# Three part products of the second block's logits in one matmul over 96 rows, keys and outputs by way of DRAM, values a tile per step

**Profile.** One profiled execution on the slowest core, in us unless ns is written; L12 is line 12 of the kernel. 1 busy time (PEld: TensorE's weight loads), 2 busy tenths in 40 slices (PEclk: granted clock), 3 DMA queues, 4 the chain that ended last, 5 costly groups with the idle time before them and its releaser, 6 DMA issues.

```text
span 2291.0 us, 37139 instructions
## 1 busy us (share of the span) xinstructions
PE 2196.2 (96%) x12724; PEld 2136.2 (93%) x12724; DVE 1608.1 (70%) x3636; ACT 1185.6 (52%) x2834; POOL 945.7 (41%) x903
## 2 busy tenths in 40 slices
PE   7999999999999999999999999998999899888899
PEld 5999999999999999999999999998999788877899
DVE  5777788777777877677787777777574775567453
ACT  4555555555556555455655555565333665466232
POOL 4314444242443514335252333424898222312487
PEclk8999999999999999999999999999999999999999
DMA  3646445554655546456454655545434221111243
GB/s 134 135 88 145 101 115 101 123 124 82 150 107 113 125 88 138 104 119 129 96 120 85 149 108 109 136 81 84 152 107 123 60 69 55 53 33 30 61 127 110
DMA packets 137494, 238.69 MB, mean 104 GB/s; under 512 B 32992, under 2 KB 75104, under 8 KB 137312
## 3 DMA queue, kind: packets, MB, share of 16 engines
q1 hardware_dynamic: 137312, 236.32, 45.2%
HBM read 214.96 MB, written 4.92 MB: 96 GB/s over the span
## 4 chain that ended last, share of the span: by engine, by line
PE 85%; DVE 6%; ACT 2%; DMA 2%; POOL 2%; issue 2%; SPq 1%; POOLq 0%; DVEq 0%; ACTq 0%
PE bank L777 80%; PE bank L865 3%; PE bank L1054 1%; DMA ctxN_raw<-in_ctx 1%; DVE hT L1427 1%; DVE ln_c L1481 1%; DVE lnb L1474 1%; POOL mring L699 1%; DVE prob L1597 1%; DVE part L1431 1%; POOL ln_c L753 1%; ACT qs L1181 0%; POOL mring L697 0%; DVE pT L1431 0%; DVE xT L1437 0%
## 5 line engine op out<-in xcount | busy, mean ns | idle before, releaser
L777 PE MATMUL bank<-ctxT,kring 128*128 128x362 f32 x3456 | 626.1, 329 | 1.1 <-DVE ctxT L1431 1.1
L697 POOL TENSOR_SCALAR mring<-stage 128x512 fp32r<-128x512 f32 x325 | 231.3, 712 | 905.8 <-PE bank L777 774.4
L777 PEld LDWEIGHTS bank<-ctxT,kring 128*128 128x128 f32 x3456 | 583.5, 189 | 3.6 <-issue 1.4
L777 PE MATMUL bank<-pT,ctxN 128*128 128x400 f32 (+1 forms) x2304 | 470.0, 351 | 0.6 <-DVE U L1431 0.4
L699 POOL TENSOR_TENSOR mring<-stage,mring 128x512 fp32r<-128x512 f32 x325 | 443.3, 1364 | 27.1
L777 PEld LDWEIGHTS bank<-pT,ctxN 128*128 128x128 f32 (+1 forms) x2304 | 407.1, 189 | 2.4 <-issue 1.2
L777 PE MATMUL bank<-hT,mring 128*128 128x400 f32 x1608 | 321.0, 349 | 12.2 <-DVE hT L1427 9.8
L777 PEld LDWEIGHTS bank<-hT,mring 128*128 128x128 f32 x1608 | 297.1, 191 | 16.0 <-issue 14.2
L777 PE MATMUL bank<-U,mring 128*128 128x400 f32 x1536 | 303.3, 348 | 8.1 <-issue 6.3
L777 PEld LDWEIGHTS bank<-U,mring 128*128 128x128 f32 x1536 | 275.3, 188 | 10.3 <-issue 7.9
L1181 ACT ACTIVATE kT<-bank,cols 128x361 fp32r<-128x361 f32 (+1 forms) x288 | 160.6, 558 | 209.4 <-PE bank L777 209.4
(11 more groups left out here) (102 smaller groups left out, 2996.0 us busy)
## 6 DMA issues: line engine op xcount, KB each, us to landing
ctxT_raw<-in_ctx SPq DMA_DIRECT2D x72, 724.0 KB, 7.2
ctxN_raw<-in_ctx SPq DMA_DIRECT2D x256, 192.0 KB, 3.6
stage<-in_wk SPq DMA_DIRECT2D x64, 256.0 KB, 4.3
stage<-in_wq SPq DMA_DIRECT2D x64, 256.0 KB, 5.6
stage<-in_wv SPq DMA_DIRECT2D x64, 256.0 KB, 4.0
stage<-in_wo SPq DMA_DIRECT2D x64, 256.0 KB, 2.7
stage<-in_fa SPq DMA_DIRECT2D x64, 256.0 KB, 2.6
stage<-in_fb SPq DMA_DIRECT2D x64, 256.0 KB, 2.6
```

What stands on the lines that cost most here:

```text
L697: nc.gpsimd.tensor_scalar(hi, src, 1.0, 1.0, ALU.mult, ALU.mult).then_inc(S.w_hi, 1)
L777: mm = pe.matmul(dst, parts_l[a], parts_r[b], start=first and k == 0, stop=last and k == len(order) - 1)
```

**Timings so far.**

- time, median of 3: 2298.16 us (2291.82 to 2299.42)
- profiled execution: 2292.78 us, span 2291.0 us
- busy: TensorE, VectorE, ScalarE, GpSimd: 2196.2, 1608.1, 1185.6, 945.7 us
- chain that ended last: TensorE 85%, VectorE 6%, ScalarE 2%, DMA 2%

**Reference program.**

```python
# block 0, for ctx twice: 16 heads of 128, 361 keys and one learned key
q = LN(x) @ wq + bq;  k = ctx @ wk + bk;  v = ctx @ wv + bv
x = x + softmax(q k^T / sqrt(128)) v @ wo + bo
x = x + gelu(LN(x) @ w_fc1 + b1) @ w_fc2 + b2
# block 1 (the "second block"): D = 512, H = 16, HD = 32
q = (layer_norm(x) @ q_w + q_b).reshape(B, 100, 16, 32)
k = (ctx @ k_w + k_b).reshape(B, 361, 16, 32);  v likewise
scores = einsum('bhqd,bhkd->bhqk', q, k) / sqrt(32)
attn = softmax(where(mask, scores, finfo.min))
x = x + einsum('bhqk,bhkd->bhqd', attn, v) @ cproj_w + cproj_b
x = x + gelu_tanh(layer_norm(x) @ fc_w + fc_b) @ proj_w + proj_b
```

**Patch.** The logit product's three parts are laid on one contraction: q3 holds the high, low and high parts of a head's query in 3 x 32 rows, k3 the high, high and low parts of its keys, so that one matmul over 96 rows gives the sum. Keys go from kT to DRAM in one transfer and come back in three, head outputs go out in one and back in four. Keys are made three steps ahead (AHEAD), value sums follow two steps behind (BEHIND), values are made one tile of 12 matmuls in each of three steps out of four. The key weights are loaded and split during the first feed-forward; the second feed-forward has part and gtmp buffers of its own, and three of its first tiles are made ahead of the last projection. The norms' matmuls and the second half's queries use bank 1.

```diff
     for j in range(4):
         add(T_MLP[0] + NF - 1 + j // 2, "1q", j)
-        add(303, "1k", j)
-        add(T_ATT1 + 10 + j, "1c", 0, j)
-        add(T_ATT1 + 29, "1c", 1, j)
+        add(T_ATT1 + 14, "1c", 0, j)
+        add(T_ATT1 + 30, "1c", 1, j)
...
-        q_masked = sb("q_masked", [P, 2, HG, 2, 4 * LQ], F32R, place["U"])
+        q3 = sb("q3", [3 * HD1, 2, HG, 4 * LQ], F32R, place["U"])
+        k3 = sb("k3", [3 * HD1, 2, HG, LT], F32R, place["U"], 12800)
...
-        V1_BANK = [5, 1, 6]
-        T1_BANK, A1_BANK = [4, 7], 6
+        K1_BANK, X1_BANK, A1_BANK = 0, 1, 6
+        T1_BANK = [4, 7]
...
-        APPLIED = [[], [], [0, 1, 2], []]
-        S_CPROJ, CPROJ = NS // 2 + 3, [[], [0], [1, 2, 3], []]
-        S_Q1 = 9
-        CPROJ_BANK = [[5, 0, 5, 0], [5, 6, 2, 3]]
+        VALUES1 = [[], [], [0, 1], [2, 3]]
+        AHEAD, BEHIND = 3, 2
+        S_CPROJ = NS // 2 + BEHIND + 1
+        S_Q1 = 10
+        CPROJ_BANK = [[1, 1, 1, 1], [5, 6, 2, 3]]
+        PARTS3 = [(0, 0, 0), (1, 0, 1), (2, 1, 0)]
+
+        def ln_bank(li):
+            return bank[X1_BANK if li in (7, 8) else M_BANK][:, 0:ROWS]
+
+        def q1_bank(Q):
+            return bank[Q % 2 if Q < 4 else X1_BANK][:, 0:ROWS]
+
+        def v1_bank(b, t):
+            return bank[[5, 6, 1][t] if b == 0 else 5]
+
+        def v1_tile(s):
+
+            b, t = divmod(s + 2, 4)
+            return (b, t) if t < TC and 1 <= b < BATCH else None
...
-                    sp.wait_ge(S.qz_ready, 2)
+                    sp.wait_ge(S.o_mm, DC * GN)
                 else:
                     sp.wait_ge(S.s1_mm, HEADS * (b - 1))
-                for i in range(HG):
-                    r = slice(i * HD1, (i + 1) * HD1)
-                    sp.dma_start(f32(q_masked[r, b % 2, i]), q_dram[b, r].rearrange("p s j n -> p s (j n)"))\
+                for k, q_part, _ in PARTS3:
+                    sp.dma_start(f32(q3[k * HD1:(k + 1) * HD1, b % 2]),
+                                 q_dram[b, :, q_part].rearrange("(i r) j n -> r i (j n)", i=HG))\
                         .then_inc(S.qm_in[b % 2], 16)
 
+            def save_k(s):
+                sp.wait_ge(S.k1_lo, s + 1)
+                sp.dma_start(k_dram[s], f32(kT[:, s % 2])).then_inc(S.k1_out[s % 2], 16)
+
+            def load_k(s):
+
+                sp.wait_ge(S.k1_out[s % 2], 16 * (s // 2 + 1))
+                if s >= 2:
+                    sp.wait_ge(S.s1_mm, HG * (s - 2) + HG)
+                else:
+                    sp.wait_ge(S.o_mm, DC * GN)
+                for k, _, k_part in PARTS3:
+                    sp.dma_start(f32(k3[k * HD1:(k + 1) * HD1, s % 2]),
+                                 k_dram[s, :, k_part].rearrange("(i r) n -> r i n", i=HG)).then_inc(S.k3_in[s % 2], 16)
+
             def save_heads(t):
+                sp.wait_ge(S.y_lo, t + 1)
+                sp.dma_start(y_dram[t], f32(heads_out[:])).then_inc(S.y_out, 16)
+
+            def load_heads(t):
 
                 b, j = divmod(t, 4)
-                sp.wait_ge(S.y_lo, t + 1)
+                sp.wait_ge(S.y_out, 16 * (t + 1))
+                if b >= NB:
+                    sp.wait_ge(S.c_mm, DC)
                 for i in range(HG):
                     r, a = slice(i * HD1, (i + 1) * HD1), j * ROWS + b % NB * LQ
-                    sp.dma_start(f32(attnT[r, :, a:a + LQ]), f32(heads_out[r, :, i * LQ:(i + 1) * LQ]))\
-                        .then_inc(S.at_in, 16)
+                    sp.dma_start(f32(attnT[r, :, a:a + LQ]), y_dram[t, r, :, i * LQ:(i + 1) * LQ]).then_inc(S.at_in, 16)
...
             load_q(1)
-            for s in range(NS + 3):
-                load_jobs(jobs_due(T_ATT1 + s - 1) + STAGE)
-                if s % 4 == 0 and s // 4 + 1 in range(2, BATCH):
-                    load_ctxT(4 * GN + s // 4 + 1)
+            save_k(0)
+            save_k(1)
+            load_k(0)
+            for s in range(NS + BEHIND):
+                if s >= BEHIND + 1:
+                    save_heads(s - BEHIND - 1)
+                if s + 1 < NS:
+                    load_k(s + 1)
+                if s + AHEAD - 1 < NS:
+                    save_k(s + AHEAD - 1)
                 if s % 4 == 1 and s // 4 + 2 < BATCH:
+                    load_ctxT(4 * GN + s // 4 + 2)
+                if s % 4 == 2 and s // 4 + 2 < BATCH:
                     load_mask(s // 4 + 2)
                 if s - 1 - S_Q1 in range(4):
                     save_q(4 + s - 1 - S_Q1)
-                if s % 4 == 1 and s // 4 + 1 in range(2, BATCH):
+                if s % 4 == 3 and s // 4 + 1 in range(2, BATCH):
                     load_q(s // 4 + 1)
-                if s >= 4:
-                    save_heads(s - 4)
+                if s >= BEHIND + 1:
+                    load_heads(s - BEHIND - 1)
+                load_jobs(jobs_due(T_ATT1 + s - 1) + STAGE)
             save_heads(NS - 1)
+            load_heads(NS - 1)
...
-            def values1(b):
-                if b == 0:
-                    pe.wait_ge(S.v1w_hi, 4)
-                    pe.wait_ge(S.v1w_lo, 4)
+            def values1(b, t, chunks):
                 i = 4 * GN + b
-                pe.wait_ge(S.cT_hi, 2 * i + 2)
-                pe.wait_ge(S.cT_lo, 2 * i + 2)
-                for t in range(TC):
-                    if t == 0 and b:
-                        pe.wait_ge(S.v1_lo, TC * (b - 1) + 1)
-                        if b in (1, 7):
-                            pe.wait_ge(S.ln_std, 8 if b == 1 else 9)
-                        elif b in (3, 4):
-                            pe.wait_ge(S.q1_lo, 4 + b)
-                        elif b == 5:
-                            pe.wait_ge(S.c_add, 3)
-                        elif b == 6:
-                            pe.wait_ge(S.ln_cent, 9 * DC)
-                    elif t == 2 and b:
-                        pe.wait_ge(S.y_lo, 4 * b - 3)
+                if chunks[0] == 0:
+                    if b == 0 and t == 0:
+                        pe.wait_ge(S.v1w_hi, 4)
+                        pe.wait_ge(S.v1w_lo, 4)
+                        pe.wait_ge(S.ln_cent, DC * 7)
+                    elif b == 0 and t == 2:
+                        pe.wait_ge(S.q1_lo, 4)
                     elif b:
-                        pe.wait_ge(S.k1_lo, 4 * b)
-                    elif t == 1:
-                        pe.wait_ge(S.q1_lo, 4)
-                    for c in range(DC):
-                        mm = split_mms(bank[V1_BANK[t]][0:TK[t], :], ctxT_c(i, c, t * P, t * P + TK[t]),
-                                       two(w1[:, c]), c == 0, c == DC - 1)
+                        pe.wait_ge(S.v1_lo, TC * b + t)
+                    pe.wait_ge(S.cT_hi, 2 * i + 2)
+                    pe.wait_ge(S.cT_lo, 2 * i + 2)
+                for c in chunks:
+                    mm = split_mms(v1_bank(b, t)[0:TK[t], :], ctxT_c(i, c, t * P, t * P + TK[t]),
+                                   two(w1[:, c]), c == 0, c == DC - 1)
+                if c == DC - 1:
                     mm.then_inc(S.v1_mm, 1)
 
             def keys1(s, chunks):
                 b, j = divmod(s, 4)
+                i = 4 * GN + b
                 if chunks[0] == 0:
                     if b == 0:
-                        tile_ready(("1k", j))
-                    if s < 2:
-                        pe.wait_ge(S.q1_lo, 3 + s)
+                        pe.wait_ge(S.k1w_hi, j + 1)
+                        pe.wait_ge(S.k1w_lo, j + 1)
+                    if j == 0:
+                        pe.wait_ge(S.cT_hi, 2 * i + 2)
+                        pe.wait_ge(S.cT_lo, 2 * i + 2)
+                    if s == 0:
+                        pe.wait_ge(S.q1_lo, 3)
                     else:
-                        pe.wait_ge(S.k1_lo, s - 1)
-                    if j == 1:
-                        pe.wait_ge(S.v1_lo, b * TC + 2)
-                    if s == S_CPROJ + 1:
-                        pe.wait_ge(S.c_add, DC)
+                        pe.wait_ge(S.k1_lo, s)
                 for c in chunks:
-                    mm = split_mms(bank[s % 2][:, 0:LT], w_cols(("1k", j), c), ctxT_c(4 * GN + b, c),
-                                   c == 0, c == DC - 1)
+                    w = [kring[:, j, p_, c * P:(c + 1) * P] for p_ in range(2)]
+                    mm = split_mms(bank[K1_BANK][:, 0:LT], w, ctxT_c(i, c), c == 0, c == DC - 1)
                 if c == DC - 1:
                     mm.then_inc(S.k1_mm, 1)
 
             def logits1(u):
+
                 s, i = divmod(u, HG)
                 b, j = divmod(s, 4)
                 if i == 0:
-                    pe.wait_ge(S.k1_hi, s + 1)
-                    pe.wait_ge(S.k1_lo, s + 1)
+                    pe.wait_ge(S.k3_in[s % 2], 16 * 3 * (s // 2 + 1))
                 if u % HEADS == 0:
-                    pe.wait_ge(S.qm_in[b % 2], 64 * (b // 2 + 1))
+                    pe.wait_ge(S.qm_in[b % 2], 16 * 3 * (b // 2 + 1))
                 if u >= 2:
                     pe.wait_ge(S.nm1_ready, u - 1)
                 else:
```

(175 more changed lines are left out.)

86 lines of the change are left out of this document (41 added, 45 removed).

**Predicted.** The prediction took TensorE to set the pace in the second block's attention, busy for 307 of 340 us. Its terms summed as 2298 - 48 - 12 + 4 = 2242 us, range 2220 to 2266.

**Effect.** New time over old: 0.9838, so faster.

The changed kernel takes 2260.78 us (2252.92 to 2265.13, 4 runs) against 2298.48 us: ratio 0.9838, 95% interval 0.9805 to 0.9871, so 37.7 us less. Its profiled execution has a span of 2258.8 us against 2291.0 us. These two traces are 32.2 us apart and not 37.7 us, because the one before is of a rather fast execution (2292.78 us).

What follows compares the result with a forecast made beforehand.

Steps and rivals of the forecast that it cites:

- 2 x 128 x 0.187 us = 48 us, all on the path: Second block's attention: two of three matmuls per logit product go, 0.187 us each, saving 48 us while TensorE is the limit.
- The merge costs no more over 96 rows: Logit products: the one matmul left, over 96 rows in place of 128, was taken to cost the same.
- 12 us for the rest: Value burst cut into tiles, its 2.2 and 3.6 us waits gone, part buffers and feed-forward tiles moved ahead: 12 us less.
- 4 us at the start: Before the first product keys cross DRAM twice, store 2.8 us and load 2.2 us, partly covered: 4 us more.
- In later steps the crossing is hidden: Later attention steps: keys are three steps ahead, so their way through DRAM was to add nothing.
- The prediction's way to the slower side: Key's store and load, queued behind outputs and queries, late by 2 us in 31 steps: 2312 us; slower given 0.05.
- The second hop at the end is covered by two feed-forward tiles: End of the attention: the outputs' second hop was to be hidden behind two feed-forward tiles, with no cost counted.
- VectorE will be waited for: Quarter of steps without values: VectorE's 7.8 us against TensorE's 5.8 us shrinks the 12 us; called the main uncertainty.

**Why the prediction was right, and where its steps were not.**

The forecast was 2242 us (range 2220 to 2266): 48 us less for removed matmuls, 12 us less for the new order of the work, 4 us more for keys that cross DRAM. It had the direction, and the range holds 2260.78 us, but the gain is 37.7 us and not 56 us. That it still lies in the range is in part luck: the first term was more than twice too large, and the second too small.

**Main cause.** Two parts of about equal size. With each logit product issued three times in the changed kernel, and all else kept, it took 2280.15 us, 17.6 us less than the 2297.78 us of the kernel before on that chip: that is the new order of keys, values, outputs and feed-forward tiles, with its DRAM hops paid. Going from three matmuls to one brings the other 19 to 21 us (2280.15 to 2260.78 us; 21 by the ratios 0.9929 and 0.9838). The intervals of these ratios leave each part uncertain by several us. In the kernel before, the same two matmuls left out alone brought 15.1 us. Which part of the new order brings its share was not separated. The traces show that with it, at the same number of logit matmuls, TensorE's idle time from first to last logit went from 35.5 to 15.2 us, and that 14.4 us of this are shorter waits for the low part of the turned probabilities (21.2 to 6.8 us).

**"2 x 128 x 0.187 us = 48 us, all on the path": the step that failed.** The price was a little high, since 0.56 us for three also holds the change to the next product. Steps limited by TensorE took 9.43 us with three matmuls and 8.13 us with one, 0.163 us each, 42 us in all. The larger error is "all on the path". Only about half came: TensorE's idle time between first and last logit rose by 15 us when the matmuls went, and its granted clock fell from 0.98 to 0.95 of that stretch, some 8 us more by an estimate (0.03 of the stretch). The seven inner steps without a value tile took 53.2 us with three matmuls and 52.3 us with one, where full price would be 9.1 us less. The prediction's own numbers said so, as it gave such a step 5.8 us of TensorE's work and 7.8 us of VectorE's, and yet it took the full price off every step and set VectorE against the 12 us only. The 21 steps with a value tile, for which it had TensorE as the limit, gave 12.5 us of 27.4 us. TensorE's busy time of 307 in 340 us, read as "TensorE is the limit", hid that single steps end by the wait for a turned part or for a probability.

**The merge costs no more over 96 rows.** That held: the next work starts 0.22 us after a matmul over 96 rows in the changed kernel, and 0.22 us after one over 128 rows in the kernel before with one logit matmul (at 1841.00 and 1841.22 us). For weight loads the Trainium skill, "TensorE: Matmul & The Clock Gate", section "LDWEIGHTS (loading the stationary operand)", says that their time goes with the columns and not with the rows. The traces agree: the median load of 100 columns took 166 ns over 96 rows and 166 ns over 128 rows.

**"12 us for the rest", and 4 us of cost.** Too low: a net of 8 us was forecast for all but the removed matmuls, and it brought 17.6 us. The waits of 2.2 and 3.6 us in front of value bursts did go, and so did two thirds of the waits for turned low parts, as the prediction had argued.

**"4 us at the start".** The head is 6.9 us longer, of which 4 us are key products moved there; 1.87 us are the wait for the first keys (2.2 to 3.7 us in the other runs in which the keys cross DRAM), and after it TensorE began at a granted clock of 0.52. About right.

**"In later steps the crossing is hidden".** Missed for two steps, where TensorE waited 2.85 and 4.50 us. The cause is the order of the issuing queue, in whose list weight loads that waited for their buffers stood ahead of the keys: with the weight loads spread over the steps both waits were gone, the stretch from first to last logit was 6.3 us shorter, and the kernel took 2253.79 us. The prediction's way to the slower side, 2 us late in each of 31 steps, did not come.

**"The second hop at the end is covered by two feed-forward tiles".** Missed: 4.5 us of matmuls, then a wait of 6.59 us, and 48 matmuls in 11.36 us in place of 9.02 us. With one hop the end was 4.8 us shorter, but the steps 7.2 us longer, and the time the same (2261.7 us): the store to DRAM earns its hop by freeing the output's tile early.

**"VectorE will be waited for".** The waits came, but the amount of its work does not explain them. Taking 13.7 us of VectorE's busy time away (by normalising 16 columns in place of 361) brought the kernel from a ratio of 0.9838 to 0.9808, 7 us, and the one with three logit matmuls from 0.9929 to 0.9895, 8 us; these intervals overlap, and the gain of going from three matmuls to one stayed near 20 us. Of the 15 us that TensorE's idle time rose by, the traces put 5.9 us down to turned low parts, 4.1 us to keys, 3.1 us to probabilities and 2.2 us to the first logits of batches. Behind the long ones stand table loads on ScalarE and VectorE instructions that ran beside GpSimd; no run takes one of these away alone, so their shares stay open.

**What to carry to other kernels.**

Price removed matmuls by the distance between steps that TensorE limits, and then ask which steps it limits: here 42 us of TensorE work removed were worth 15 us in one order of the work and about 20 us in another (a difference within the noise), because waits beside them stayed or grew. A hop through DRAM is hidden only if nothing ahead of it in the issuing queue's list can block: spread loads that wait for a ring, or place them behind the urgent one. And a second hop may be worth its latency when it frees a tile early.

**What the runs showed of the hardware.**

A wait can cost more than its length. After the wait of 4.50 us, six matmuls took 1.88 us in place of 1.16 us; after one of 3.29 us, with the weight loads spread, six took 1.16 us. In the new order the granted clock from first to last logit was 0.98 with 15 us of idle TensorE and 0.95 with 31 us; in the old order it was 0.97 with 36 us and 0.93 with 51 us. So the sum of the idle time alone doesn't set it.

One instruction of VectorE can take much longer while GpSimd works. In the changed kernel a normalising of 361 columns took 0.409 us in the median, but 21 of 96 took 0.5 to 1.76 us, and each of these overlapped an instruction of GpSimd.

A change of table is two loads of 1.28 us on ScalarE around one norm, and TensorE waited 2.18 us and then 0.96 us soon after. The Trainium skill, "ScalarE: Activation LUTs", section "What ACT_TABLE_LOAD costs", gives 1283 ns for the load and some 1380 ns of drain beside it. The trace agrees on the load. It shows no such drain: the first load began 0.01 us after the instruction ahead of it had ended, and the next instruction started 1.30 us after the load began.
